# Linear attention and a routed feed-forward on one core: part of the x statistics to ScalarE, roots of the logit variances to ScalarE and VectorE, one VectorE operation moved

**Trace summary.** How to read it: one execution, slowest core, us unless ns; L and a number is a source line. 1 busy time by engine, 2 the same in 40 slices (tenths; PEclk the granted TensorE clock), 3 DMA queues, 4 the chain that set the end, 5 groups by cost and what they waited for, 6 DMA issues and landing times.

```text
span 1148.2 us, 26217 instructions
## 1 busy us (share of the span) xinstructions
PE 966.7 (84%) x7780; PEld 706.1 (61%) x7781; DVE 978.8 (85%) x2167; ACT 727.1 (63%) x1832; POOL 757.8 (66%) x1257
## 2 busy tenths in 40 slices
PE   7999999999999999999857742232689999999994
PEld 6988888888888888888623321112545555555552
DVE  5999999999999999999877777788867777777773
ACT  3557777777777777777774355514656565656552
POOL 7876679798787987879659950000056666676664
PEclk9999999999999999999987775566979999999998
DMA  5546767677676777767483100000045555455541
GB/s 183 154 136 232 251 227 251 229 242 255 229 250 229 249 240 238 245 233 245 191 328 130 62 1 0 0 0 0 10 138 169 166 168 165 161 172 169 169 147 41
DMA packets 59323, 192.44 MB, mean 168 GB/s; under 512 B 10462, under 2 KB 10462, under 8 KB 59232
## 3 DMA queue, kind: packets, MB, share of 16 engines
q1 hardware_dynamic: 42912, 143.30, 37.3%
q0 software_dynamic: 16320, 47.98, 12.8%
HBM read 103.43 MB, written 93.32 MB: 171 GB/s over the span
## 4 chain that ended last, share of the span: by engine, by line
DVE 45%; PE 25%; issue 12%; POOL 11%; ACT 4%; POOLq 1%; DMA 1%; SPq 0%; DVEq 0%; ACTq 0%
DVE y_pair L868 10%; DVE stats L858 10%; DVE big L879 10%; DVE qkv L872 4%; POOL big L583 3%; POOL qT L548 2%; POOL qT L539 2%; PE bank L1531 2%; PE q_banks L1554 2%; PE q_banks L1553 2%; PE q_banks L1555 2%; PE bank L1555 2%; PE bank L1554 2%; PE bank L1553 2%; DVE mvx L863 2%
## 5 line engine op out<-in xcount | busy, mean ns | idle before, releaser
L1334 PE MATMUL q_banks<-w_hi,y_pair 128*128 128x200 f16 x1024 | 257.6, 252 | 4.6 <-DVE g_lo L892 4.0
L1335 PE MATMUL q_banks<-w_lo,y_pair 128*128 128x200 f16 x1024 | 257.5, 251 | 0.0
L1336 PE MATMUL q_banks<-w_hi,y_pair 128*128 128x200 f16 x1024 | 257.4, 251 | 0.0
L583 POOL DMA_INDIRECT big<-out_dram,idx_g x104 | 106.6, 1025 | 174.8 <-ACT idx_g L780 141.8
L646 ACT ACTIVATE squares<-big,mvx 128x512 f16<-128x512 f32 x256 | 186.1, 728 | 51.9 <-DVE big L879 51.5
L427 POOL TENSOR_SCALAR y<-big,nm,rs 128x512 f32<-128x512 f32 x256 | 194.7, 768 | 14.0
L639 ACT ACTIVATE y_pair<-bank 128x512 f16<-128x512 f32 x256 | 152.8, 597 | 78.7 <-PE bank L1320 78.7
L868 DVE TENSOR_TENSOR y_pair<-bank,y_pair 128x512 f16<-128x512 f32 x256 | 174.4, 681 | 9.8 <-ACT y_pair L639 9.7
L858 DVE BATCH_NORM_STATS2 stats<-big 128x6 f32<-128x512 f32 x256 | 174.4, 682 | 0.0
L1320 PE MATMUL bank<-ident,y 128*128 128x128 f32 x1024 | 156.5, 276 | 2.2 <-POOL y L427 1.3
L1320 PEld LDWEIGHTS bank<-ident,y 128*128 128x128 f32 x1024 | 122.7, 141 | 55.7 <-POOL y L427 19.9
(11 more groups left out here) (289 smaller groups left out, 2467.3 us busy)
## 6 DMA issues: line engine op xcount, KB each, us to landing
big<-in_L_attn_x_dram SPq DMA_DIRECT2D x128, 512.0 KB, 4.4
out_dram<-big SPq DMA_DIRECT2D x128, 512.0 KB, 2.9
big<-in_L_ffn_experts_dram SPq DMA_DIRECT2D x8, 1024.0 KB, 5.3
big<-out_dram,idx_g POOLq DMA_INDIRECT x104, 3.4
out_dram<-big,idx_s POOLq DMA_INDIRECT x100, 2.8
big<-in_L_attn_wo_dram SPq DMA_DIRECT2D x2, 128.0 KB, 2.7
big<-in_L_attn_wq_dram SPq DMA_DIRECT2D x1, 128.0 KB, 2.6
big<-in_L_attn_wk_dram SPq DMA_DIRECT2D x1, 128.0 KB, 2.8
```

Source lines behind the costliest of these rows:

```text
L583: pool.indirect_dma_start(xg[:, j], None, rows, bass.IndirectOffsetOnAxis(ap=idx_g[:, j:j + 1], axis=0), bounds_check=B * N - 1, oob_is_er ...
L1334: nc.tensor.matmul(o, y_hi[:, k % 4, f], w_hi[:, c, w], start=c == 0, stop=False)
L1335: nc.tensor.matmul(o, y_hi[:, k % 4, f], w_lo[:, c, w], start=False, stop=False)
L1336: ins = nc.tensor.matmul(o, y_lo[:, k % 4, f], w_hi[:, c, w], start=False, stop=c == CH - 1)
```

**Timings so far.**

| | before |
|---|---|
| median of 3 runs | 1152.2 us (1150.18 to 1152.33) |
| the profiled execution | 1149.96 us, span 1148.2 us |
| VectorE (DVE) busy | 978.8 us, 85% |
| TensorE (PE) busy | 966.7 us, 84% |
| GpSimd (POOL) busy | 757.8 us, 66% |
| ScalarE (ACT) busy | 727.1 us, 63% |
| chain that ended last, by engine | DVE 45%, PE 25%, issue 12%, POOL 11%, ACT 4% |

**Task.**

```python
def reference(x, wq, wk, wv, wo, gate_w, experts):      # cut
    h = layernorm(x)                                    # eps 1e-5, no scale
    Q, K, V = h @ wq.T, h @ wk.T, h @ wv.T              # 64 wide
    energy = einsum('bnd,bne->bde', K, V)
    x = x + sqrt(3/64) * (Q @ energy) @ wo.T
    h = layernorm(x)
    gates = sinkhorn(h @ gate_w)                        # 8 experts, 8 rounds
    gate_values, idx = top_k(gates.T, 512)              # each expert takes 512 tokens of a batch
    out_e = (h[idx] @ experts) * straight_through(gate_values)
    x = x + scatter_set(zeros, idx, out_e)
```

**Patch.** Three things are changed. The second tile of every third pair from pair 20 on (36 tiles) gets its statistics from ScalarE: in step q - 3 a sum over the tile, from which come the mean and a shift, in step q - 2 the sum of (x - mean)^2 / 512; VectorE's statistics and their reduction are left out for it. In those two steps ScalarE's first square of x1 moves behind the copy of qT. The roots of the logit variances, which GpSimd took by pow in six pieces, become a Sqrt on ScalarE and a reciprocal on VectorE, once per batch from step 37 on; GpSimd's product of variance and 1/deviation is made per batch and no longer per pair. VectorE forms the second rest of y in front of the rest of q, k, v, except in the steps in which a batch's product g is made.

```diff
+        def second_by_act(q):
+            return q > LAG and q % 3 == 2
...
@@ gpsimd
             def normalise(q):
-                v, m, r = vpx[:, h], nm[:, h], rs[:, h]
-                pool.wait_ge(s_mv, 2 * q + 2)
+                v, m, r = vpx[:, h], nm[:, h], rs[:, 2 * q:2 * q + 2]
+                pool.wait_ge(s_mv, dve_tiles(q + 1))
+                if second_by_act(q):
+                    pool.wait_ge(s_xv, act_tiles(q + 1))
...
-                nc.gpsimd.tensor_tensor(sd0[:, 2 * q:2 * q + 2], v, r, ALU.mult).then_inc(s_sd, 1)
...
+            def deviations(b):
+                k = slice(b * TB, (b + 1) * TB)
+                link(G.tensor_scalar(sd0[:, k], mvx[:, k, 1], LN_EPS, SY ** -2, ALU.add, ALU.mult))
+                return G.tensor_tensor(sd0[:, k], sd0[:, k], rs[:, k], ALU.mult)
...
             def assemble(b):
-                link(G.tensor_tensor(var_p[:, :], var_p[:, :], sq_o[:, :], ALU.subtract))
-                link(G.tensor_scalar(var_p[:, :], var_p[:, :], (SQ * SLOG) ** -2, LN_EPS, ALU.mult, ALU.add))
+                G.tensor_tensor(var_p[:, :], var_p[:, :], sq_o[:, :], ALU.subtract).then_inc(s_vb, 1)
                 yield
-                for f, t in ((0, 6), (6, 12), (12, 17), (17, 22), (22, 27), (27, 32)):
-                    link(G.tensor_tensor(r1[:, b * TB + f:b * TB + t], var_p[:, f:t],
-                                         mhalf[:, 0:1].to_broadcast([P, t - f]), ALU.pow))
-                    yield
+                link(deviations(b))
+                yield
...
+                pool.wait_ge(s_rb, b + 1)
                 link(G.tensor_tensor(lg_1[:, :].rearrange("p (t j) -> p t j", j=X), ...
@@ scalar
+            def x_sum(q):
+                n = act_tiles(q)
+                act.wait_ge(s_ld[q % 4], (q // 4 + 1) * 16)
+                if n > 0:
+                    act.wait_ge(s_xv, n)
+                nc.scalar.activation(act_junk, xr[:, q % RING, 1], ACT.Copy, accum_out=sum_x[:, :]).then_inc(s_xs, 1)
+            def x_mean(q):
+                act.wait_ge(s_xs, act_tiles(q) + 1)
+                nc.scalar.activation(mvx[:, 2 * q + 1, 0:1], sum_x[:, :], ACT.Copy, scale=1.0 / E)
+                nc.scalar.activation(shift_x[:, :], sum_x[:, :], ACT.Copy, scale=-E ** -1.5).then_inc(s_xm, 1)
+            def x_variance(q):
+                act.wait_ge(s_xm, act_tiles(q) + 1)
+                nc.scalar.activation(act_junk, xr[:, q % RING, 1], ACT.Square, bias=shift_x[:, :], scale=E ** -0.5,
+                                     accum_out=mvx[:, 2 * q + 1, 1:2]).then_inc(s_xv, 1)
+            def deviations(b):
+                act.wait_ge(s_vb, b + 1)
+                nc.scalar.activation(var_p[:, :], var_p[:, :], ACT.Sqrt, bias=eps_1[:, :],
+                                     scale=(SQ * SLOG) ** -2).then_inc(s_sdb, 1)
...
                 if s + 1 < NPAIR:
                     high(s + 1, 0)
-                if a2:
+                if s >= ROOTS and (s - ROOTS) % PB == 0:
+                    deviations((s - ROOTS) // PB)
+                sums, squares_of_x = s + 3 < NPAIR and second_by_act(s + 3), s + 2 < NPAIR and second_by_act(s + 2)
+                if sums:
+                    x_sum(s + 3)
+                elif squares_of_x:
+                    x_variance(s + 2)
+                elif a2:
                     square(m, 0)
                 if a1:
                     qkv_high(s)
                 logits(s, a1, a2)
+                if sums:
+                    x_mean(s + 3)
...
                 if 0 < s <= NPAIR:
                     copy_qT(s - 1)
+                if a2 and (sums or squares_of_x):
+                    square(m, 0)
                 if a2:
                     square(m, 1)
@@ vector
             def x_stats(q, i):
+                if i == 1 and second_by_act(q):
+                    return
...
             def x_moments(q):
-                for i in range(2):
+                for i in range(1 if second_by_act(q) else 2):
...
+            def inverse_deviations(b):
+                dve.wait_ge(s_sdb, b + 1)
+                nc.vector.reciprocal(r1[:, b * TB:(b + 1) * TB], var_p[:, :]).then_inc(s_rb, 1)
...
                 if m >= 0:
                     add(m, 1)
+                if s + 1 < NPAIR and not g_step:
+                    rest(s + 1, 1)
                 if s < NPAIR:
                     qkv_rest(s)
                 if g_step:
                     g_rest(s // PB - 1, s)
-                if s + 1 < NPAIR:
-                    rest(s + 1, 1)
+                    if s + 1 < NPAIR:
+                        rest(s + 1, 1)
                 if s + 3 < NPAIR:
                     x_stats(s + 3, 1)
                     x_moments(s + 3)
+                if s >= ROOTS and (s - ROOTS) % PB == 0:
+                    inverse_deviations((s - ROOTS) // PB)
```

More of the change, by code:

```diff
@@ L105, in linear_attention_moe_kernel @@
         rstd = sb("rstd", [P, GT], F32)
-        rs = sb("rs", [P, 2, 2], F32)
+        rs = sb("rs", [P, K], F32)
         nm = sb("nm", [P, 2, 2], F32)
@@ L220, in linear_attention_moe_kernel @@
         idx_s = sb("idx_s", [P, GT], I32)
+        act_junk = win_list[:, 0:E // P].rearrange("p b l -> p (b l)")
+        sum_x = sb("sum_x", [P, 1], F32)
+        shift_x = sb("shift_x", [P, 1], F32)
         x_v = x.rearrange("b (p g t) e -> b g p t e", p=P, t=2)
@@ L234, in linear_attention_moe_kernel @@
         s_mv = sem("x_moments_done")
+        s_xs = sem("x_summed_by_act")
+        s_xm = sem("x_mean_by_act")
+        s_xv = sem("x_variance_by_act")
         s_pool = sem("pool_chain")
@@ L266, in linear_attention_moe_kernel @@
         s_asm = sem("batches_of_logits_assembled")
+        s_vb = sem("variances_of_batch_done")
+        s_sdb = sem("deviations_of_batch_done")
+        s_rb = sem("deviations_of_batch_inverted")
         s_sink = [sem(f"sinkhorn_half{h}_steps") for h in range(2)]
@@ L342, in logits_out, with act_tiles, dve_tiles @@
             return lgp[:, LAG + m:LAG + m + n, f:f + X]
+        START = 2 * PB + 5
+        ROOTS = START
+        def second_by_act(q):
+            return q > LAG and q % 3 == 2
+        def act_tiles(q):
+            return sum(second_by_act(n) for n in range(q))
+        def dve_tiles(q, i=0):
+            return 2 * q + i - act_tiles(q)
         def by_tile(a):
@@ L375, in _ @@
                 if q >= 4:
-                    sp.wait_ge(s_bn, 2 * (q - 4) + 2)
+                    sp.wait_ge(s_bn, dve_tiles(q - 3))
                 load(q)
@@ L384, in _ @@
                         sp.wait_ge(s_sq, 2 * m)
-                        sp.wait_ge(s_bn, 2 * (m - 1 + RING - 4) + 2)
+                        sp.wait_ge(s_bn, dve_tiles(m - 1 + RING - 3))
                         load(m - 1 + RING)
@@ L517, in assemble @@
                 G.engine_nop().then_inc(s_asm, 1)
-            START = 2 * PB + 5
             work = None
@@ L528, in _ @@
                 pass
+            deviations(B - 1).then_inc(s_sd, 1)
             for _ in assemble(B - 2):
@@ L854, in x_stats @@
             def x_stats(q, i):
-                k = 2 * q + i
+                if i == 1 and second_by_act(q):
+                    return
                 if i == 0:
@@ L860, in x_moments @@
             def x_moments(q):
-                for i in range(2):
-                    dve.wait_ge(s_bn, 2 * q + i + 1)
+                for i in range(1 if second_by_act(q) else 2):
+                    dve.wait_ge(s_bn, dve_tiles(q, i + 1))
                     nc.vector.bn_aggr(mvx[:, 2 * q + i], stats[:, q % 2, i]).then_inc(s_mv, 1)
@@ L959, in _ @@
             V.scalar_tensor_tensor(v_l, ssq1[:, k_l], 1.0 / E, v_l, ALU.mult, ALU.subtract).then_inc(s_var1, 1)
-            dve.wait_ge(s_sd, NPAIR)
+            dve.wait_ge(s_sd, 1)
             chain(V.tensor_tensor(A_l.rearrange("p (s i j) -> p s i j", i=2, j=X), logits_in(m, PB),
```

**Outcome.** About level: a run takes 0.32% more time than it did.

| | before | after |
|---|---|---|
| median of 7 runs | 1152.2 us (1150.13 to 1152.75) | 1155.21 us (1154.21 to 1156.36) |
| ratio to before | | 1.0032, 95% interval 1.002 to 1.0043 |
| the profiled execution | 1149.96 us, span 1148.2 us | 1156.36 us, span 1154.6 us |

The change makes the kernel slower, by 3.0 us by the medians and 3.7 us by the ratio; 4.7 us faster had been forecast.

What follows compares the result with a forecast made beforehand. VectorE was taken to bound the fused steps, TensorE close behind: of 25 us taken off VectorE, 11 could be had, less 7 for the later variance, net 4 us; predicted 1147.5 us, range 1139 to 1156.

Steps and rivals of the forecast that it cites:

- lets the projection start earlier and mostly protects the rest: VectorE's two rests exchanged: the projection was to start earlier, mostly protecting the rest of the gain; no size given.
- TensorE's floor: Steps with both halves: TensorE needs 4.14 us against VectorE's 4.24, so about 11 us of VectorE's 25 can be had.
- The wait for the variance: ScalarE's variance about 1.2 us later; TensorE's transposes wait about 0.2 us in one step of three, 7 us given back.
- strongest way to the other side: ScalarE, almost full, delivers high parts and variances 0.5 us or more later per three steps; near 1164 us; slower: chance 0.20.
- GpSimd's lighter load: Pow of the variances and one product per pair leave GpSimd; left out of the sum, since GpSimd does not end the chain.

**Why the prediction was wrong.**

The main cause of the slower time is the new order of VectorE's two rests (the second rest of y, now in front of the rest of q, k, v) in the first 18 steps, where the second half of a step doesn't run yet: with the old order in these steps alone the kernel took 1151.28 us, a ratio of 1.0001 to before, against 1.0032 with the change whole, 3.6 us. The prediction had the order as a help and gave it no number: "lets the projection start earlier and mostly protects the rest". This step failed.

**What the order does there.** The chain that ended last of the changed kernel in a step of that stretch (start, us, what):

```profile
58.35 0.49 ACT qkv L701
58.84 0.07 ACT lg L714
58.91 0.50 ACT y_pair L669
...
59.43 0.69 DVE y_pair L936
60.13 0.46 DVE qkv L940
60.59 0.60 DVE stats L926
61.19 0.23 DVE mvx L931 x2
...
61.50 0.19 POOL vpx L447
```

and that of the kernel before in such a step, where VectorE does not wait in between:

```profile
55.47 0.46 DVE qkv L872
55.93 0.60 DVE y_pair L868
56.53 0.60 DVE stats L858
57.13 0.23 DVE mvx L863 x2
...
57.44 0.19 POOL vpx L420
```

The second rest (y_pair) needs the second high part, which ScalarE makes behind the high part of q, k, v and the logits. In the old order VectorE forms the rest of q, k, v meanwhile. In the new one it waits for the high part, and the rest of q, k, v, 0.46 us, stands behind the wait and in front of the statistics for which GpSimd waits. From the start of the high part of q, k, v to GpSimd's first operation on these statistics it is 61.50 - 58.35 = 3.15 us, against 57.44 - 54.59 = 2.85 us before. By the starts of ScalarE's first high part, two such steps took 6.81 us before (3.18 + 3.63) and 7.11 after (3.18 + 3.93): 2.5 us from step 0 to 17. The prediction was worked out for the later steps only, and asked of the order what it gives TensorE, not what VectorE waits for when its work is reordered.

**In the later steps the order is worth nothing or less.** With the change's statistics on ScalarE and the old order everywhere the kernel took 1150.83 us, with the new order in the later steps 1151.28 us, no difference that the intervals separate. With all statistics on VectorE the new order closes a ring through ScalarE of 4.38 us a step, and 1169.1 us came out, against 1152.84 us with the old order. "Protects the rest" is not borne out: also where ScalarE's variance comes early, the old order is the faster one (1141.53 against 1147.39 us), and three later steps take 12.42 us with either.

**TensorE's floor was read rightly.** The prediction took 4.14 us a step as TensorE's own time, so 0.10 us a step and 11 us in all to be had, though 25 us leave VectorE. With ScalarE's variance pass (the sum of squared differences from the mean) moved 1.9 us forward in its list (its start behind the logits' copy of step q - 3 went from 3.16 to 1.24 us), three steps took 12.42 us = 3 x 4.14. With the old order as well the kernel took 1141.53 us, a ratio of 0.9913, 10 us below before and 11 us below the kernel in which only the roots were changed (1152.84 us).

**The wait for the variance was named, and sized a little too small.** The prediction had TensorE's transposes wait 0.2 us in three steps for a variance that comes later from ScalarE, 7 us in all. Moving the pass forward gave 7.3 us by the ratios with the new order of the rests (0.9969 against 1.0032) and 9.3 us with the old one (0.9913 against 0.9994); by the traces 8.6 and 9.0 us from step 18 to 127, 0.24 to 0.25 us for each of the 36 tiles. So compared with the roots alone (1152.84 us), ScalarE's statistics with the old order and the late variance bring 2.0 us (1150.83), where 4 were forecast.

**ScalarE was not too full.** The prediction's strongest way to the other side was a ScalarE, almost full, that hands over high parts and variances 0.5 us or more later still in three steps. That isn't what happened: the same instructions with the variance at an earlier place kept ScalarE busy for 61.80 of 70 us, 61.60 in the changed kernel (230 to 300 us of each trace), and took 7.3 us less. What counted was where the pass stood, not how much ScalarE had to do.

**The roots were left out of the sum.** The roots of the logit variances, by ScalarE and VectorE in GpSimd's place, cost 1.5 us when they alone were changed (1152.84 us, ratio 1.0013, 1.0004 to 1.0022): the trace shows a table load in the loop (0.95 us more from step 36 to 39) and a VectorE operation per batch (0.2 us more in 16 steps). GpSimd's lighter load shows no gain: the first 18 steps, where the chain before runs through GpSimd too, took 57.67 against 57.69 us.

So the sum, by the ratios and in this sequence: roots +1.5 us, ScalarE's statistics -2.2, the new order in the later steps +0.8 (not certain), in the first 18 steps +3.6; together +3.7. The terms are not independent: the order costs 4.4 us with ScalarE's statistics and 16.6 us with all statistics on VectorE.

The prediction's own arithmetic is slightly off: 4 us below 1152.2 is 1148.2 and not 1147.5 us, and 36 times 0.5 us above that is 1166 and not 1164 us.

**What to carry to other kernels.**

Work taken off a full engine is worth only the room of the next one (here 0.10 us a step), and only if the engine that takes it over delivers as early as the first one did: here a pass 1.9 us earlier in ScalarE's list was worth 7 to 9 us, with the same work. When an operation is moved in an in-order list, look in every stage, the filling of the pipeline too, at what it waits for and what has stood in front of it to cover that wait.

**What the runs showed of the hardware.**

ScalarE loads a table when the first Sqrt comes, in step 37 (instructions of ScalarE in order of time, kernel after):

```profile
170.09 1.28 ACT L730 ACT_TABLE_LOAD   x1
171.39 0.32 ACT L730 ACTIVATE var_p<-var_p,eps 128x32 f32<-128x32 f32 x1
171.62 0.71 ACT L676 ACTIVATE squares<-big,mvx 128x512 f16<-128x512 f32 x1
```

It is the only one inside the loop (the other stands at 0.81 us): the copies and squares behind it go on with the same table. Before, this load stood behind the loop, at 591.45 us; how much of its cost in the loop is got back there, no run separates. The Trainium skill, "ScalarE: Activation LUTs", section "What ACT_TABLE_LOAD costs", gives about 1283 ns for the load and 1380 ns for a drain, 2.66 us a switch. The load agrees to the digit (1283 ns). A drain of that length this case does not show: the high part in front began at 169.48 and took 0.60 us, so it ended where the load began, the Sqrt began 1.30 us after the load did, and the steps from 36 to 39 lost 0.95 us with the roots alone and 1.23 us in the changed kernel.

A change of place is not free of its small parts: the two scalings of one value per partition, 128x1, took 0.21 us each on ScalarE, and each sum behind a pass 0.19 us for reading the accumulator, beside 0.62 us for the pass over 512 values.

The start-up differs from run to run: the copy of step 0's logits began between 20.95 and 23.15 us in the eight profiled executions. In the two compared here, the last of the weights landed 1.0 us later in the second (7.28 against 6.27 us), and the projection's matmuls of 200 columns came 0.17 us apart (1.2 columns a nanosecond, the level of 1.2 GHz) until 18.6 us in the kernel before and until 22.0 us in the one after, then 0.09 us (2.3 a nanosecond, the level of 2.4 GHz). In both kernels TensorE had done small products of 8 columns or one, with waits between them, and the first transposes before the projection began. The column of the granted clock says 1.00 for 14 to 18 and 18 to 22 us in both all the same.
